# A two-sample decoder stack in one launch: residual add of the cross attention on VectorE, a second reload of the exponential table, and a new order of the steps

## The chip, the cores and the metric

The kernel runs on the 8 cores of one Trainium2 chip. Each core handles two of the sixteen samples and never talks to another core. The metric is the device time in microseconds of the slowest core, as a median over executions.

## The reference

A sample is 128 rows of 256 features. It goes through a causal self attention (16 heads of 16), a cross attention over a context of 128 rows, two local layers (8 heads of 64, rotary factors, l2-normalised queries and keys) and, inside each of the two, a gated two-layer MLP. Cut to its skeleton, it computes:

```
x = x + self_attn(layernorm(x))
x = x + cross_attn(layernorm(x), ctx)          # with b_q, b_k, b_v, b_o
h = layernorm(x)
for l in range(2):
    q, k, v = split(shift_token(h) @ wqkv[l])  # l2norm, scale, rotary
    h = h + local_attention(q, k, v) @ wo[l]
    g = layernorm(shift_token(h)) * ln_g[l] + ln_b[l]
    a, b = split(g @ w1[l] + b1[l])
    h = h + (a * gelu(b, exact)) @ w2[l] + b2[l]
x = x + h
```

All data and matmuls are f32, apart from the causal mask.

## The kernel before

Everything of one sample fits in one tile of 128 partitions, so nothing is tiled over rows. Each core holds two samples, 0 and 1, and each sample has four PSUM banks of its own, B[0] to B[3] (in the profile they show as `pair`). Work moves between the engines through semaphores: TensorE multiplies and transposes into a bank, ScalarE or VectorE reads the bank into SBUF, GpSimd does small elementwise work (`rn` and `rstd` by a power, `share`, sums with biases).

The order of the work is written out by hand in the text `ORDER`: a list of steps such as `0: scores 1`, where the number ahead is the sample. Every engine walks the whole list from top to bottom and issues only the steps that it has a function for. An engine therefore never overtakes within its own list: a step that waits holds up everything behind it on that engine, of both samples. In the names of steps the numbers are the phase (0 self attention, 1 cross attention, 2 and 3 local attention) or the MLP or local layer (0, 1), and then the quad, group or tile.

Steps that the prediction speaks of:

- `residual`: TensorE adds `XB` (the rows plus the output bias) into the bank of the cross output projection, by a matmul with the identity. `output projection 1 0` and `1 1` then accumulate on it.
- `statistics 2`, `normalise 2`: the layer norm between the cross attention and the first local layer. `deviations n` is GpSimd's reciprocal square root for statistics n. `rows_before` says where statistics and normalisation read.
- `add n`: VectorE takes an output projection out of its bank (`add 1` is that of the cross attention).
- `transpose rows n` (TensorE), `read rows n` (ScalarE, two copies into `xL` for a local layer), then `project heads l g` and `project values l`.
- `squares l g` (ScalarE, `sq`), `rotate`, `sums`, `add keys`, `normalise keys` (VectorE), `key norms`, `query norms` and `add queries` (GpSimd), and `transpose heads l g` (TensorE): the path from a projection of heads to the transposed heads.
- `exponential table` and `gelu table`: a 128x1 activation into `spare`, whose result nobody reads. It makes ScalarE hold the table of that function; a load is put ahead of an activation where its function needs another table than the last one.
- `rotary factors` and `pad` on GpSimd. SyncE's queue waits for `padded` before it starts the weights of the second layer.

The exponentials of a quad are four activations, with the row sum read out behind each; `gates` are the gelus of a first-layer tile.

## Time and profile before

| | |
|---|---|
| median of 3 runs | 145.57 us (145.42 to 145.95) |
| the profiled execution, its own time | 144.9 us |
| its span on the slowest core (core 5) | 142.9 us |
| spans of the 8 cores | 142.0 to 142.9 us |
| busy: TensorE, VectorE, ScalarE, GpSimd | 92%, 64%, 55%, 32% |
| granted TensorE clock | 1.0 of full speed on all cores |

The span runs from the first to the last instruction of a core; the execution's own time has 2.0 us around it. A busy share of 92% says that TensorE has something in its pipeline nearly all the time, not that it is at its peak there: the ends of matmuls are modelled, and a short wait ahead of a transposition hides in the modelled end of the one before.

### The profile page before, as it was taken

Reading aid. Unit: us, or ns where it says so; the run is one execution under the profiler, and the core shown is the slowest. Engines: PE = TensorE matmul, PEld = TensorE weight load, DVE = VectorE, ACT = ScalarE, POOL = GpSimd, SP = SyncE. Lnnn points to the kernel's source line nnn. Section 1 sums busy time; section 2 is a strip of 40 time slices with the busy share of each in tenths; the row PEclk is TensorE's granted clock in tenths of the full one; section 3 lists DMA queues with packets and bytes.
Section 4 is the critical chain, followed back from the end, with each engine's and each line's share of the span. In section 5 each row is a group of like instructions: output and inputs, shape, how many; then the busy total and the mean of one; then the engine's idle time right before and its main releaser. Section 6 shows DMA issues by size and latency. Waiting matters only on the chain.

```text
span 142.9 us, 3557 instructions; the slowest of 8 cores (142.0 to 142.9 us)
## 1 busy us (share of the span) xinstructions
PE 131.2 (92%) x984; PEld 102.7 (72%) x984; DVE 90.9 (64%) x240; ACT 79.2 (55%) x297; POOL 46.1 (32%) x85
## 2 busy tenths in 40 slices
PE   5969998998799899998999999999997898999991
PEld 4666866976666586856676999996783576899990
DVE  0324889887998749988536463289429954754251
ACT  2212899932999424468986231443499378531361
POOL 7110000205930214866824210029305733450000
PEclk9999999999999999999999999999999999999999
DMA  2899942399600000000059995000000000000002
GB/s 61 174 307 341 268 92 62 129 226 303 197 5 5 2 5 0 0 0 0 5 143 318 253 297 189 0 2 0 5 0 0 0 7 0 0 0 0 5 0 73
DMA packets 7585, 12.41 MB, mean 87 GB/s; under 512 B 2364, under 2 KB 6672, under 8 KB 7056
## 3 DMA queue, kind: packets, MB, share of 16 engines
q1 hardware_dynamic: 7136, 12.06, 29.8%
q8 instruction: 9, 0.15, 0.5%
q10 hardware_dynamic: 432, 0.13, 0.4%
q14 instruction: 8, 0.07, 0.2%
HBM read 11.93 MB, written 0.26 MB: 85 GB/s over the span
## 4 chain that ended last, share of the span: by engine, by line
PE 69%; DVE 7%; ACT 5%; issue 5%; DMA 5%; POOL 4%; SPq 2%; DVEq 0%; ACTq 0%; POOLq 0%
PE pair L871 14%; PE pair L830 12%; PE pair L880 7%; PE pair L815 6%; DMA w_self<-in_w_self 5%; ACT probs L1158 4%; PE pair L744 3%; POOL rots_sin L1277 2%; PE pair L732 2%; PE pair L845 2%; PE pair L631 2%; PE pair L797 2%; PE pair L785 2%; PE pair L624 2%; PE pair L741 2%
## 5 line engine op out<-in xcount | busy, mean ns | idle before, releaser
L1158 ACT ACTIVATE probs<-pair,negmax 128x128 f32<-128x128 f32 x64 | 23.2, 437 | 6.3 <-DVE negmax L987 6.3
L830 PE MATMUL pair<-w_qkv,xL 128*128 128x256 f32 (+1 forms) x80 | 22.3, 423 | 0.0
L871 PE MATMUL pair<-hT,w 128*128 128x128 f32 (+1 forms) x176 | 22.0, 275 | 0.0
L871 PEld LDWEIGHTS pair<-hT,w 128*128 128x128 f32 (+1 forms) x176 | 21.4, 190 | 0.7 <-issue 0.2
L1284 POOL TENSOR_TENSOR rn<-ss,minus_half 128x4 f32<-128x4 f32 x16 | 16.6, 1042 | 13.8 <-DVE ss L1048 13.8
L1208 ACT ACTIVATE gate<-pair,b 128x128 f32<-128x128 f32 (+1 forms) x24 | 8.7, 368 | 16.1 <-PE pair L871 16.0
L830 PEld LDWEIGHTS pair<-w_qkv,xL 128*128 128x128 f32 x80 | 14.6, 190 | 4.0 <-issue 2.4
L1158 ACT ACTIVATION_READ_ACCUMULATOR probs<-pair,negmax 128x1 f32 x64 | 17.2, 277 | 0.0
L1239 POOL COPY share<-rec 128x128 f32<-128x128 f32 (+1 forms) x16 | 5.5, 344 | 30.9 <-DVE rec L1001 30.9
L1158 ACT ACTIVATE probs<-pair,negmax,rn 128x128 f32<-128x128 f32 x32 | 14.3, 467 | 0.1
L1087 DVE SCALAR_TENSOR_TENSOR heads_T<-pair,b,gate 128x128 f32<-128x128 f32 x20 | 6.9, 349 | 10.6 <-ACT gate L1208 10.6
L987 DVE TENSOR_REDUCE negmax<-pair 128x4 f32<-128x512 f32 x16 | 10.5, 680 | 2.2 <-PE pair L720 2.0
L1231 POOL TENSOR_TENSOR rstd<-vare,minus_half 128x1 f32<-128x1 f32 x10 | 5.5, 553 | 18.0 <-DVE vare L921 18.0
L880 PE MATMUL pair<-w,heads_T 128*128 128x256 f32 x40 | 10.8, 380 | 0.0
L1008 DVE COPY pT<-pair 128x512 f32<-128x512 f32 (+1 forms) x16 | 9.3, 610 | 0.6 <-PE pair L748 0.3
L1191 ACT ACTIVATE sq<-pair 128x512 f32<-128x512 f32 x8 | 4.8, 600 | 7.9 <-PE pair L830 7.8
L1289 POOL TENSOR_TENSOR wide<-wide 128x256 f32<-128x256 f32 x8 | 5.9, 735 | 9.6 <-DVE wide L1058 9.5
L815 PE MATMUL pair<-wo_loc,oT 128*128 128x256 f32 x32 | 8.5, 393 | 0.2
L1055 DVE TENSOR_TENSOR wide<-pair,rots 128x512 f32<-128x512 f32 x8 | 5.5, 686 | 4.6 <-ACT sq L1191 4.5
L1179 ACT COPY scale<-pair 128x128 f32<-128x128 f32 (+1 forms) x16 | 5.7, 359 | 4.6 <-PE pair L765 2.7
L1199 ACT COPY heads_T<-pair 128x512 f32<-128x512 f32 x8 | 4.7, 586 | 6.5 <-PE pair L845 6.5
L1015 DVE TENSOR_TENSOR oT<-pair,scale 128x128 f32<-128x128 f32 (+1 forms) x16 | 5.7, 353 | 3.7 <-ACT scale L1179 3.2
(124 smaller groups left out, 260.4 us busy)
## 6 DMA issues: line engine op xcount, KB each, us to landing
w_qkv<-in_w_qkv SPq DMA_DIRECT2D x2, 1536.0 KB, 10.5
w<-in_w SPq DMA_DIRECT2D x2, 1386.0 KB, 11.9
w<-in_w SPq DMA_DIRECT2D x2, 640.0 KB
wo_loc<-in_wo_loc SPq DMA_DIRECT2D x2, 512.0 KB, 7.4
w_self<-in_w_self SPq DMA_DIRECT2D x3, 256.0 KB, 5.6
w_cross<-in_w_cross SPq DMA_DIRECT2D x1, 768.0 KB, 7.3
X<-in_x SPq DMA_DIRECT2D x2, 128.0 KB, 4.2
C<-in_ctx SPq DMA_DIRECT2D x2, 128.0 KB, 6.3
```

What stands on the lines that cost most here:

```text
L815: last = pe.matmul(m.B[PROJ_BANK[phase]][:, 0:D], m.oT[:, t, :], w[:, t, :], start=t == 0 and phase != CROSS, stop=t == tiles - 1)
L830: last = pe.matmul(bank[:, at:at + width], m.xL[:, k, :], w_qkv[l][:, k, col:col + width], start=k == 0, stop=k == KT - 1)
L871: last = pe.matmul(bank[0:n, at:at + P], w_1[l][:, k, col:col + n], m.hT[:, k, :], start=k == 0, stop=k == KT - 1)
L880: last = pe.matmul(m.B[2][:, 0:D], m.hid[f], w_2[l][:, f, :], start=f == 0, stop=f == FT - 1)
L987: dve.tensor_reduce(m.negmax[j][:], m.B[j].rearrange("p (h c) -> p h c", h=QUAD), AX.X, ALU.max, negate=True).then_inc(m.s_negmax_ready, 1)
L1008: dve.tensor_copy(m.pT[j][:, 0:heads].rearrange("p h c -> p (h c)"), m.B[bank][:, 0:heads * P]).then_inc(read, 1)
L1015: dve.tensor_tensor(m.oT[:].rearrange("p t c -> p (t c)")[:, at:at + n], m.B[OUT_BANK[phase][g]][:, 0:n], m.scale[:, at:at + n], ALU.mult) ...
L1087: dve.scalar_tensor_tensor(m.hid[f][0:nf, :], bank[0:nf, 0:P], b_1[0:nf, l, 0, f:f + 1], m.gate[f % 3][0:nf, :], ALU.add, ALU.mult).then_i ...
L1158: last = act.activation(m.probs[j][:, h, :], block, ACT.Exp, scale=scale, bias=m.negmax[j][:, h:h + 1], accum_out=m.rsum[:, at:at + 1])
L1208: act.activation(m.gate[f % 3][0:nf, :], bank[rows, at:at + P], ACT.Gelu, bias=b_1[rows, l, 1, f:f + 1]).then_inc(m.s_gate_ready, 1)
L1284: pool.tensor_tensor(m.rn[:, g, w], m.ss[:, g, w], minus_half[:, 0:QUAD], ALU.pow).then_inc((m.s_rq_ready, m.s_rk_ready)[w], 1)
L1289: pool.tensor_tensor(m.ra[g][:, 0:HALF], m.ra[g][:, 0:HALF], m.rb[g][:, 0:HALF], ALU.add).then_inc(m.s_q_ready, 1)
```

## The change

Four things change in the code. The matmul `residual` is gone, and the cross output projection starts its bank itself, behind a wait for the bank to have been read. `add 1` on VectorE, which was a copy out of the bank, becomes a sum of the bank and `XB`. `statistics 2` waits for that sum and reads `X` in SBUF, where it had read the bank as soon as the projection was done; `normalise 2` reads `X` too. And `ORDER` is another list of the same steps (without `residual`), among which the table steps stand elsewhere: behind the gelus of sample 1's first MLP there are now an exponential, a gelu and again an exponential one, and the one behind the last gelu of the kernel is gone.

```diff
             def project_out(m, phase, g):
...
+                if phase == CROSS:
+                    pe.wait_ge(m.s_pT_ready[PROJ_BANK[CROSS]], CROSS + 1)
...
-                                     start=t == 0 and phase != CROSS, stop=t == tiles - 1)
+                                     start=t == 0, stop=t == tiles - 1)
...
-            def residual(m):
-
-                pe.wait_ge(m.s_xb_ready, 1)
-                pe.wait_ge(m.s_pT_ready[PROJ_BANK[CROSS]], CROSS + 1)
-                pe.matmul(m.B[PROJ_BANK[CROSS]][:, 0:D], ident[:], m.XB[:], start=True, stop=False)
...
             def statistics(m, n):
...
-                    dve.wait_ge(m.s_proj_bank, CROSS + 1)
+                    dve.wait_ge(m.s_added, ADD_CROSS)
...
-                pieces = [rows_before(m, n)] if n <= LN_LOCAL else [m.Y[:, 0:P], m.B[2][:, 0:P]]
+                pieces = [m.X[:]] if n <= LN_LOCAL else [m.Y[:, 0:P], m.B[2][:, 0:P]]
...
             def add_back(m, phase):
...
-                    dve.tensor_copy(m.X[:], m.B[PROJ_BANK[CROSS]][:, 0:D]).then_inc(m.s_added, 1)
+                    dve.wait_ge(m.s_xb_ready, 1)
+                    dve.tensor_tensor(m.X[:], m.B[PROJ_BANK[CROSS]][:, 0:D], m.XB[:], ALU.add).then_inc(m.s_added, 1)
```

Of the list `ORDER`, two lines of the stretch behind the first MLP of sample 1:

```diff
-0: add keys 1 1, add queries 1 1, gelu table 1
+0: exponential table 1, read heads 1 0, add queries 1 1, add keys 1 1
```

What the new list does to the engines shows in their own rows. The first place is TensorE at the end of the cross attention. In the names, the last number is the sample and the one ahead of it the buffer: `pT2_1` is buffer 2 of sample 1. L785 is `attend`, L765 `transpose shares`, L617 `transpose rows`, L824 `residual`, L815 `output projection`, L830 a projection of the first local layer. Before:

```order
L785 MATMUL pair1_1<-pT2_1,Vc_1 32x128 x4
L785 MATMUL pair1_1<-pT3_1,Vc_1 32x128 x4
L765 MATMUL pair0_1<-ident,share_1 128x128
L617 MATMUL pair1_0<-ident,C_0 128x128 x2
L824 MATMUL pair0_1<-XB_1,ident 128x256
L815 MATMUL pair0_1<-wo_cross,oT_1 128x256 x2
L830 MATMUL pair0_0<-w_qkv0,xL_0 128x256 x4
L830 MATMUL pair1_0<-w_qkv0,xL_0 128x256 x4
L617 MATMUL pair1_1<-ident,C_1 128x128 x2
L830 MATMUL pair1_0<-w_qkv0,xL_0 128x512 x2
L830 MATMUL pair0_1<-w_qkv0,xL_1 128x256 x4
```

The same place of the changed kernel (its line numbers are 15 to 21 lower here: L768 `attend`, L748 shares, L600 `transpose rows`, L800 `output projection`, L809 a local projection):

```order
L748 MATMUL pair0_1<-ident,share_1 128x128
L768 MATMUL pair1_1<-pT2_1,Vc_1 32x128 x4
L768 MATMUL pair1_1<-pT3_1,Vc_1 32x128 x4
L600 MATMUL pair1_0<-ident,C_0 128x128 x2
L800 MATMUL pair0_1<-wo_cross,oT_1 128x256 x2
L809 MATMUL pair0_0<-w_qkv0,xL_0 128x256 x4
L809 MATMUL pair1_0<-w_qkv0,xL_0 128x256 x4
L600 MATMUL pair1_1<-ident,C_1 128x128 x2
L809 MATMUL pair0_1<-w_qkv0,xL_1 128x256 x4
```

`residual` is gone, the shares are transposed ahead of the last two `attend`, and sample 0's projection of values no longer stands between the transposed rows of sample 1 and the first projection that reads them.

The second place is ScalarE between the last gelus of the first MLP and the exponentials of the second local layer. `spare` is a table step, `gate` a gelu, `xL` `read rows`, `sq` `squares`, `probs` the exponentials, `Vl` the local values. Before:

```order
L1208 ACTIVATE gate2_1<-pair0_1,b_1 42x128
L1213 ACTIVATE spare<-warm 128x1
L1195 COPY Vl_0<-pair1_0 128x512
L1199 COPY heads_T_0<-pair1_0 128x512
L1121 COPY xL_1<-pair0_1 128x128
L1122 COPY xL_1<-pair0_1 128x127
L1158 ACTIVATE probs0_0,rsum_0<-pair0_0,negmax0_0,rn_0 128x128 x4
L1191 ACTIVATE sq_1<-pair0_1 128x512
L1191 ACTIVATE sq_1<-pair1_1 128x512
L1158 ACTIVATE probs1_0,rsum_0<-pair1_0,negmax1_0,rn_0 128x128 x4
```

And now:

```order
L1188 ACTIVATE gate2_1<-pair0_1,b_1 42x128
L1193 ACTIVATE spare<-warm 128x1
L1179 COPY heads_T_0<-pair0_0 128x512
L1193 ACTIVATE spare<-warm 128x1
L1101 COPY xL_1<-pair0_1 128x128
L1102 COPY xL_1<-pair0_1 128x127
L1179 COPY heads_T_0<-pair1_0 128x512
L1193 ACTIVATE spare<-warm 128x1
L1171 ACTIVATE sq_1<-pair0_1 128x512
L1138 ACTIVATE probs0_0,rsum_0<-pair0_0,negmax0_0,rn_0 128x128 x4
L1171 ACTIVATE sq_1<-pair1_1 128x512
L1138 ACTIVATE probs1_0,rsum_0<-pair1_0,negmax1_0,rn_0 128x128 x4
```

The table step behind the gelus was a gelu one; the three that stand there now are exponential, gelu and exponential. The first squares of sample 1 stand ahead of the exponentials, not behind them.

The third place is GpSimd around the cross attention's start: L1239 is `spread shares`, L1257 `add bias` of the self attention's output, L1231 `deviations`, L1275 and L1277 `rotary factors`. Before:

```order
L1239 COPY share_1<-rec_1 128x128
L1257 TENSOR_TENSOR XB_1<-X_1,b_o 128x256
L1231 TENSOR_TENSOR rstd_1<-vare_1,minus_half 128x1
L1257 TENSOR_TENSOR XB_0<-X_0,b_o 128x256
L1275 TENSOR_TENSOR rots0<-rot,qks 128x64
L1277 TENSOR_TENSOR rots_sin0<-rot,qks 128x4x32 x2
```

And now (L1219 shares, L1255 and L1257 rotary factors, L1230 `pad`, L1237 `add bias`, L1211 `deviations`; of the four pairs of rotary rows the last stands here):

```order
L1255 TENSOR_TENSOR rots1<-rot,qks 128x64
L1257 TENSOR_TENSOR rots_sin1<-rot,qks 128x4x32 x2
L1230 MEMSET w_20 128x256
L1230 MEMSET w_21 128x256
L1237 TENSOR_TENSOR XB_1<-X_1,b_o 128x256
L1211 TENSOR_TENSOR rstd_1<-vare_1,minus_half 128x1
```

All rotary factors and both pads stand ahead of sample 1's `add bias` and `deviations 1` now; before, the factors came behind them and the pads in the first local attention.

## Rows read from the trace of the kernel before

**Rows 1.** The page: busy time, share and instructions of each engine.

```profile
PE 131.2 (92%) x984; PEld 102.7 (72%) x984; DVE 90.9 (64%) x240; ACT 79.2 (55%) x297; POOL 46.1 (32%) x85
```

**Rows 2.** Busy us by stretch: PE, PEld, DVE, ACT, POOL, granted clock, DMA.

```profile
34.90:47.50 12.60, 11.40 (x104) 7.80 (x103) 11.19 (x25) 12.53 (x71) 6.00 (x17) 1.00 0.24 77
...
96.60:103.40 6.80, 6.80 (x47) 4.75 (x45) 4.98 (x12) 2.75 (x7) 4.67 (x5) 1.00 0.01 2
107.00:124.20 17.20, 15.22 (x109) 10.25 (x108) 12.35 (x33) 12.54 (x39) 8.91 (x13) 1.00 0.01 1
124.20:140.00 15.80, 15.78 (x117) 14.74 (x116) 7.21 (x23) 5.88 (x14) 2.00 (x3) 1.00 0.01 1
```

**Rows 3.** The chain that ended last, 107 to 114 us: start, us, what.

```profile
107.18 0.61 ACT sq L1191
...
109.52 1.06 POOL rn L1284
...
113.00 0.85 DVE wide L1070
...
113.99 0.63 PE pair L845 x4
```

**Rows 4.** ScalarE in order of time: start, us, line, operation, idle before.

```profile
76.95 0.37 ACT L1179 COPY scale<-pair 128x256 f32<-128x256 f32 x1 [1.02 <-PE pair L769]
77.34 1.28 ACT L1213 ACT_TABLE_LOAD   x1
...
103.43 1.28 ACT L1158 ACT_TABLE_LOAD   x1 [0.33 <-DVE negmax L994]
...
106.48 1.30 ACT L1191 ACTIVATE sq<-pair 128x512 f32<-128x512 f32 x2
```

**Rows 5.** TensorE in order of time, the second local attention.

```profile
116.50 1.99 PE L815 MATMUL pair<-wo_loc,oT 128*128 128x256 f32 x8
```

**Rows 6.** The chain that ended last, residual matmuls and a VectorE add.

```profile
32.73 0.43 DVE X L1037
33.25 0.44 DVE bn L916
...
42.46 0.67 PE pair L824 x2
...
50.12 0.49 PE pair L824 x2
```

**Rows 7.** ScalarE in order of time, self and cross attention.

```profile
20.75 0.34 ACT L1179 COPY scale<-pair 128x128 f32<-128x128 f32 x1
...
21.85 0.37 ACT L1158 ACTIVATE probs<-pair,negmax 128x128 f32<-128x128 f32 x1
...
38.06 0.45 ACT L1127 COPY Vc<-pair 128x128 f32<-128x128 f32 x2
```

**Rows 8.** TensorE's transposition of sample 1's rows, first local layer.

```profile
54.82 0.38 PE L617 MATMUL pair<-ident,C 128*128 128x128 f32 x2
```

**Rows 9.** ScalarE's second copy of those rows.

```profile
55.51 0.27 ACT L1122 COPY xL<-pair 128x127 f32<-128x127 f32 x1
```

**Rows 10.** GpSimd in order of time.

```profile
29.75 0.29 POOL L1239 COPY share<-rec 128x128 f32<-128x128 f32 x1 [2.04 <-DVE rec L1001]
...
34.37 0.55 POOL L1231 TENSOR_TENSOR rstd<-vare,minus_half 128x1 f32<-128x1 f32 x1 [0.29 <-DVE vare L921]
...
35.57 0.37 POOL L1275 TENSOR_TENSOR rots<-rot,qks 128x64 f32<-128x64 f32 x1
...
39.21 0.87 POOL L1277 TENSOR_TENSOR rots_sin<-rot,qks 128x128 f32<-128x128 f32 x2
...
71.10 0.56 POOL L1250 MEMSET w<- 128x256 f32 x2
```

**Rows 11.** The last factors' loads: issues on SyncE's queue, us to landing.

```profile
L576 SPq DMA_DIRECT2D qks<-in_k_scale x2: 429/434/438, 22.7 to 23.7; - x2
...
DMA to landing us min/median/max: 4.2/4.5/4.7
```

411 lines of the change are left out of this document (196 added, 215 removed).

## Prediction

> **What bounds the kernel now.** I read the page first. TensorE is busy for 131.2 of the span's 142.9 us [rows 1], more than any other engine by 40 us, and its granted clock is 1.00 in every stretch [rows 2], so no part of the time is a lowered clock. But a mean of 92% hides different stretches, so the second view is busy time by stretch. From 124.2 to 140.0 us, the second MLP, TensorE is busy for 15.78 of 15.80 us: nothing but less TensorE work makes that shorter. From 107.0 to 124.2, the second local attention, it is busy for 15.22 of 17.20, the loosest stretch of all, and its modelled ends hide more. From 34.9 to 47.5, the cross attention, ScalarE is busy for 12.53 of 12.60: there the exponentials set the pace and TensorE follows [rows 2]. The third view, the chain that ended last, says what the loose stretch waits for. TensorE's transposition of sample 1's second group of heads starts at 113.99, and behind it, back to 107.18, stand no matmuls: ScalarE's squares, then VectorE and GpSimd in turns [rows 3]. ScalarE's own list shows why the squares are late. The exponential table is loaded at 103.43 for 1.28 us, the load is directly ahead of the exponentials that need it, and both squares of sample 1 are queued behind these, at 106.48 [rows 4]. TensorE issues in order, so with it sample 0's output projection, five steps further down its list, starts only at 116.50 [rows 5].
>
> **The change part by part.** I go by the profile's own time, 144.9 us, and add the 0.67 us by which the median, 145.57, lies above it at the end. Times below are on the clock of the profile before.
>
> *Self attention.* ScalarE reads the shares from 20.75 to 21.09 and starts sample 1's exponentials at 21.85, with a copy that waits for TensorE between the two [rows 7]. The new order has the exponentials directly behind the shares. They can start at about 21.15: minus 0.7. That ScalarE is what the next stretch hangs on makes me count all of it.
>
> *Cross attention.* The two copies of sample 1's context values, 0.45 us in the middle of ScalarE's full stretch [rows 7], move ahead of it: minus 0.4. The residual matmuls cost TensorE 0.67 us for sample 0 and 0.49 for sample 1 on the chain [rows 6]. The first lies in ScalarE's full stretch and gives back nothing; the second stands right ahead of sample 1's output projection, where TensorE has all it needs: minus 0.5. The sum on VectorE takes what the copy took (an add from a bank takes 0.43 us), but it now stands ahead of the statistics, which start 0.52 us after it [rows 6]. For sample 0 the attends of sample 1 cover that, and for sample 1 the projections of sample 0, which fill most of the time from 50.61, the residual's end [rows 6], to 54.82 [rows 8]. I cost it at 0; with the cover gone it is 0.52 us a sample.
>
> *GpSimd.* Rotary factors and pads now stand ahead of sample 1's `add bias` and `deviations 1`. The factors take from 35.57 to 40.08, 4.5 us, and a pair of pads 0.56 [rows 10]. They can start when the last share is spread (29.75 before, about 28.3 now) and the scales have landed: the last is issued at 23.7 and lands 4.5 later, 28.2 [rows 11]. So they end near 33.4, `add bias` and `deviations` follow to about 34.7, against 34.92 before [rows 10]: 0. If GpSimd starts them only at 30.05, as the share before allows, they are 1.5 us later, and behind them wait sample 1's normalisation and its transposed rows on TensorE. What SyncE's queue has behind the pads, the second layer's weights, starts at about 34 rather than at 71.7, the end of the pads [rows 10]. They queue behind the first layer's, so nothing that is needed sooner waits for them: 0 as well.
>
> *First local layer.* TensorE's transposition of sample 1's rows starts at 54.82, and ScalarE's second copy of them ends at 55.78 [rows 8, 9]. Before, a projection of values of sample 0 stood in that gap. In the new order sample 1's projection of heads comes straight after: 0.96 us, less the 0.22 of the transposition, plus about 0.1 to start: plus 0.8. The rest of that attention has the same waits in another order; laid out with the same durations it comes out even.
>
> *The table loads.* The last gelu is now followed by an exponential, a gelu and again an exponential step, with copies between them. Each changes the function, so I expect three loads where one was: 3 times 1.28 and 0.1 for the step itself, 4.1 us. ScalarE is idle there for 6.80 less 2.75, 4.05 us, of 96.6 to 103.4 [rows 2], and the load at 103.43 goes. Laid out in order: last gelu to 98.2 (its matmul comes earlier now), load to 99.6, heads of sample 0 to 100.3, load to 101.7, rows of sample 1 to 102.2, heads to 102.7, load to 104.1, first squares of sample 1 to 104.8, exponentials from 104.8, against 104.7 before. The two wasted loads fill idle time and cost 0.1 us, which I leave out.
>
> Here a rule can be weighed. Before the load at 77.34 ScalarE ends a copy at 77.32, and the load takes 1.28 [rows 4]: nothing beside the load is seen. The Trainium skill, page "ScalarE: Activation LUTs", section "What ACT_TABLE_LOAD costs", has 1.38 us of drain on top of the same 1.28 for every switch. By that rule the three would take 4.1 us more than laid out here. I go by the row.
>
> *What the loads' place gives.* Sample 1's first squares end at 104.8 and not at 107.1, so VectorE rotates and sums group 0 while the exponentials run. The second squares end near 107.4, and VectorE comes to group 1's rotation at about 109.7. GpSimd's power for the keys takes 1.06 [rows 3] and its sum of the queries follows, to about 111.9. The transposition of heads that started at 113.99 [rows 3] then starts at 112.0: minus 2.0, and all that TensorE has behind it moves up, the output projection at 116.50 first [rows 5]. From there both chains have the same parts, down to the second MLP, which is TensorE's own work in both [rows 2].
>
> Sum: minus 0.7, 0.4, 0.5, plus 0.8, minus 2.0: minus 2.8 us. 144.9 less 2.8 is 142.1, and with 0.67 a median of 142.8 us.
>
> *Bounds.* No row has the whole of the new order, so each term is bounded by its neighbours. The self attention's term lies between 0 and 0.76 (21.85 less 21.09), the residual's between 0 and 1.16, the rows' between 0.2 and 1.0. The squares' term lies between 0.9 (VectorE and GpSimd take as long per group as before and only the head start of part of a group is left) and 3.0 (the waits behind 113.99 shrink as well, since sample 1's exponentials stop queueing behind sample 0's shares). The best ends together (0.76, 0.4 and 1.16 less, 0.2 more, 3.0 less) give a median of 140.4, the worst (1.0 more, 0.9 less) 145.7.
>
> **The rivals.**
>
> *The gain at the squares is lost again.* VectorE and GpSimd are in order too. Sample 1's scaled maximum waits for GpSimd's query norms, 1.06 us each [rows 3], and sample 0's outputs queue behind it on VectorE. Then the transposition comes earlier but the output projection does not, and only part of the first four terms and 0.3 of the last is left: 144.9 less 1.1, a median of 144.5. For it: 12.35 us of VectorE's work in 17.2 [rows 2] is not little. Against it: the squares are late by queueing, not by work.
>
> *GpSimd's factors stand in the way.* They start at 30.05, sample 1's cross attention starts 1.5 us later, and ScalarE's full stretch has a hole: 142.8 plus 1.3, 144.1.
>
> *Table loads on the path: slower.* If a load holds ScalarE for longer than its row shows, by once its length, all three delay the squares and the exponentials of both samples, by 3.8 us in full, since the idle time is used up at 104.8. That gives 142.8 plus 3.8, 146.6. It decides from 3.5 us of delay on (2.8 plus 0.73). The 1.02 us of idle time ahead of 76.95 are put down to TensorE, not to a load [rows 4], and the copy and the load touch: I give it little. The rule of the Trainium skill named above, page "ScalarE: Activation LUTs", would make it 4.1 us and 146.9.
>
> *The change does nothing.* The chain is so full of other waits that they fill every hole: 145.5. The stretch 124.2 to 140.0 speaks for it, but only there.
>
> **How the numbers follow.** The forecast, 141.2 to 143.8, has a chance of 0.53; the squares' gain lost 0.20; GpSimd in the way 0.10; nothing 0.08; slower by the loads or otherwise 0.09. Half a percent, 0.73 us, is what a measurement of this kernel can tell from no change; so faster is below 144.84. From the forecast, GpSimd's case and 0.15 of the lost gain: 0.78. Within half a percent: the rest of the lost gain and the case of nothing, 0.13. Slower: 0.09. The range reaches from 140.8, near the best ends, to 145.2, which leaves the slower case, most of the case of nothing and little else outside.
>
> **What would show it.** In the profile of the changed kernel: six loads of tables, three of them between the gelus of the first MLP and the exponentials behind, of 1.28 us each and with no gap of their own; sample 1's first squares in that stretch ahead of the exponentials of sample 0; the stretch between the two MLPs about 2 us shorter and TensorE idle for less than 1.98 us in it; sample 1's exponentials of the self attention about 0.7 us nearer to the shares; a TensorE wait of about 0.8 us for `xL` in the first local layer, new; `padded` passed at about 34 us. The prediction is wrong if the second local attention is as long as before, if ScalarE idles behind a table load, or if TensorE stands in front of sample 1's cross rows for GpSimd.

## The result: 0.6% slower where 1.9% faster was forecast

| | before | after |
|---|---|---|
| median | 145.61 us (145.02 to 146.86, 12 runs) | 146.62 us (145.19 to 161.59, 12 runs) |
| ratio of after to before | | 1.0061, 95% interval 1.0034 to 1.0088 |
| the profiled execution, its own time | 144.9 us | 145.76 us |
| spans of its 8 cores | 142.0 to 142.9 us | 142.4 to 143.9 us |

The forecast was 142.8 us (140.8 to 145.2), and faster. The time lies outside the range, on the side that had a chance of 0.09. Ratios leave out executions in which one die (four of the eight cores) ran over 1% longer than the other at a lowered clock, or which lay over 1.5% above the kernel's fastest, while medians hold them, which is why some stand near 150 or 160 us.

The page of the changed kernel, core 2, has nearly the same busy times as before [rows 1]: no engine got much more work.

```profile
PE 131.2 (91%) x980; PEld 101.3 (70%) x980; DVE 90.3 (63%) x240; ACT 80.2 (56%) x298; POOL 46.9 (33%) x85
...
L1193 ACT ACT_TABLE_LOAD x6 | 7.7, 1283 | 2.6 <-issue 2.5
```

So the difference is in the waits. The slowest core alone misleads here, so I read the same steps of TensorE on all eight cores of a profile. The table has, of one profiled execution of each kernel, the median over its cores of the time at which TensorE starts a step. No core of either has a lowered clock. Both executions are among the faster ones of their kernels (144.9 and 145.76 us), so the table shows what the order does, and not the whole 0.6%.

| start of (us) | before | after |
|---|---|---|
| first projection of the self attention | 7.31 | 8.25 |
| scores of the self attention, sample 0 | 12.44 | 12.78 |
| scores of the cross attention, sample 0 | 32.65 | 32.92 |
| scores of the cross attention, sample 1 | 38.83 | 39.51 |
| first projection of the first local layer | 51.04 | 51.55 |
| first MLP | 79.10 | 80.16 |
| output projection, second local layer | 116.15 | 116.56 |
| second MLP | 123.90 | 124.31 |
| the end of the last matmul | 139.62 | 140.11 |

From the first MLP to the output projection, 37.05 us become 36.43 (sums of the medians of each core's steps, as for all steps below): 0.62 won. Ahead of that, 1.06 us are lost. I go through it in order.

**The start.** TensorE in order of time, core 2 (start, us, engine, line, what, idle before it and what ended that):

```profile
7.95 2.02 PE L607 MATMUL pair<-xT,w_self 128*128 128x128 f32 x16 [1.05 <-DMA w_self<-in_w_self]
```

The new order projects sample 0's queries first, and their weights are the second part that SyncE's queue loads; the keys' are the first. That wait is 1.05 us here; on no core of before are more than 0.3 us shown ahead of the first projection. TensorE of before waits too, but further on, for the values' weights, the third part. Core 5 of before:

```profile
7.33 2.02 PE L624 MATMUL pair<-xT,w_self 128*128 128x128 f32 x16 [0.30 <-DMA w_self<-in_w_self]
10.44 1.10 PE L631 MATMUL pair<-w_self,xT 128*128 128x256 f32 x4 [1.09 <-DMA w_self<-in_w_self]
```

So the first projection starts 0.94 us later and the scores only 0.34.

In a second profile of the changed kernel (`after_again`, core 6) the wait ahead of the first projection was 1.79 us, and here the clock comes in. TensorE's row, and three stretches (start and end, length, busy us of PE, PEld, DVE, ACT and POOL, then granted clock, DMA share, GB/s):

```profile
9.09 3.37 PE L607 MATMUL pair<-xT,w_self 128*128 128x128 f32 x16 [1.79 <-DMA w_self<-in_w_self]
```

```profile
7.20:10.80 3.60, 1.81 (x9) 1.74 (x9) 0.94 (x4) 0.13 (x1) 0.39 (x1) 0.68 0.98 295
10.80:14.40 3.60, 3.42 (x20) 2.75 (x20) 1.44 (x3) 0.98 (x4) 0.15 (x1) 0.84 1.05 311
14.40:18.00 3.60, 3.60 (x32) 2.71 (x32) 1.79 (x3) 1.21 (x7) 0.00 (x0) 1.00 0.94 291
```

The sixteen matmuls take 3.37 us and not 2.02. The granted clock of 0.68 and 0.84 in two stretches is a mean of time at full speed, 2.4 GHz, and time at 1.2 GHz, and before it fell TensorE had waited for the weights. The mean over this core's span is 0.988 and its span 144.8 us. A core pays about 1.6 us for such a fall: over all 12 executions of the changed kernel, 73 spans of cores with a full clock have a median of 142.9 us and 18 with a mean clock near 0.988 have 144.55. The metric is that of the slowest of eight cores, so one such core is enough. Core by core, at a full clock, the two kernels are nearly equal: where both ran in one call (that of `after_again`), the medians are 143.2 us for the changed kernel and 143.0 for the one before.

**Self attention.** The exponentials do stand directly behind the shares (on core 2 the shares' copy starts at 20.36 and the exponentials at 20.50), and still the step from sample 1's scores to sample 0's cross scores is 14.10 us where it had been 14.16. VectorE on core 2 shows where the gain goes:

```profile
25.68 0.61 DVE L1002 COPY b_v<-b_rows 64x256 f32<-64x256 f32 x2 [0.96 <-DMA b_o<-in_b_o]
```

This is `spread bias`, which waits for a load. In the list it now stands ahead of sample 0's two output projections of the self attention, where it had stood behind them, and all that VectorE has to do behind it waits too. On the cores whose load has landed (1, 3, 5 and 6, no wait shown) the step takes 13.81 to 13.95 us; with a wait of 0.37 to 0.42 it takes 14.25 to 14.33, and here, with 0.96, 14.86. Before, 0.42 us of this wait on core 0 cost nothing: 14.16. So the new order is worth 0.2 to 0.35 us in this stretch, and each us of this wait takes about one back.

**GpSimd.** The rotary factors, pads, `add bias` and `deviations` of sample 1, core 2:

```profile
29.12 0.29 POOL L1219 COPY share<-rec 128x128 f32<-128x128 f32 x1
30.66 0.32 POOL L1255 TENSOR_TENSOR rots<-rot,qks 128x64 f32<-128x64 f32 x1 [1.25 <-DMA qks<-in_k_scale]
...
35.05 0.57 POOL L1230 MEMSET w<- 128x256 f32 x2
35.57 0.73 POOL L1237 TENSOR_TENSOR XB<-X,b_o 128x256 f32<-128x256 f32 x1
36.26 0.55 POOL L1211 TENSOR_TENSOR rstd<-vare,minus_half 128x1 f32<-128x1 f32 x1
```

Behind it, TensorE's transposition of sample 1's rows waits for 1.03 us:

```profile
37.47 0.41 PE L600 MATMUL pair<-ident,xn 128*128 128x128 f32 x2 [1.03 <-DVE xn L922]
```

The chain that ended last has the reason in one row, the scales' way to SBUF:

```profile
24.06 6.46 DMA qks<-in_k_scale
```

6.46 us, where [rows 11] had 4.2 to 4.7. The factors start at 28.65 to 30.66 us over the eight cores. On the two above 30 sample 1's cross scores are 0.4 and 0.55 us late, on the others not. It can be more. In the profile of `after_again`, core 0, TensorE waits longer at the same place, and its clock falls there:

```profile
36.89 0.41 PE L600 MATMUL pair<-ident,xn 128*128 128x128 f32 x2 [1.45 <-DVE xn L922]
```

```profile
36.00:39.60 3.60, 2.10 (x12) 1.92 (x13) 2.74 (x6) 2.74 (x16) 0.23 (x1) 0.83 0.93 279
39.60:43.20 3.60, 3.60 (x30) 2.84 (x29) 2.35 (x5) 2.61 (x15) 0.29 (x1) 0.69 1.02 323
```

This core's step between the two cross scores takes 8.80 us for the usual 6.57.

**Cross attention.** The scores of sample 1 stand 0.39 us further behind those of sample 0 (median step 6.18 to 6.57), where I had expected 0.4 less. ScalarE on core 0 of the changed kernel, whose scores of sample 0 start at 33.04:

```profile
35.39 0.43 ACT L1107 COPY Vc<-pair 128x128 f32<-128x128 f32 x2 [4.95 <-PE pair L614]
35.71 0.38 ACT L1138 ACTIVATE probs<-pair,negmax 128x128 f32<-128x128 f32 x1
```

and on core 0 of the kernel before, whose scores start at 32.43:

```profile
34.42 0.37 ACT L1158 ACTIVATE probs<-pair,negmax 128x128 f32<-128x128 f32 x1 [3.81 <-DVE negmax L987]
```

The copies of `Vc` did move ahead of the exponentials, as forecast. But there they wait for a projection of TensorE that ends behind the scores, and the exponentials wait with them: 2.67 us behind the scores and not 1.99.

**First local layer.** The wait that I had foreseen stands where it should, and the step from the first projection to the MLP grows from 28.08 to 28.61:

```profile
57.15 1.10 PE L809 MATMUL pair<-w_qkv,xL 128*128 128x256 f32 x4 [0.72 <-ACT xL L1102]
```

**Tables and squares.** ScalarE, core 2, from the last gelu of the first MLP:

```profile
100.03 0.36 ACT L1188 ACTIVATE gate<-pair,b 42x128 f32<-42x128 f32 x1
100.41 1.28 ACT L1193 ACT_TABLE_LOAD   x1
101.70 0.20 ACT L1193 ACTIVATE spare<-warm 128x1 f32<-128x1 f32 x1
101.92 0.59 ACT L1179 COPY heads_T<-pair 128x512 f32<-128x512 f32 x1
102.52 1.28 ACT L1193 ACT_TABLE_LOAD   x1
...
105.08 1.28 ACT L1193 ACT_TABLE_LOAD   x1
...
106.78 0.60 ACT L1171 ACTIVATE sq<-pair 128x512 f32<-128x512 f32 x1 [0.20 <-PE pair L809]
...
109.57 0.60 ACT L1171 ACTIVATE sq<-pair 128x512 f32<-128x512 f32 x1 [0.43 <-PE pair L809]
```

Three loads of 1.28 us, each with the next instruction 0.01 to 0.02 us behind it. The squares wait for TensorE, not for ScalarE's queue. TensorE's side of it, and the two steps whose times I had forecast:

```profile
107.48 1.99 PE L809 MATMUL pair<-w_qkv,xL 128*128 128x256 f32 x8
...
115.12 0.66 PE L824 MATMUL pair<-ident,wide 128*128 128x128 f32 x4
...
117.66 1.99 PE L800 MATMUL pair<-wo_loc,oT 128*128 128x256 f32 x8
```

This core came to the first MLP at 81.21, core 5 of before at 79.44. Counted from there, the first squares start 25.57 us on where they had started at 27.04 [rows 4], 1.5 us earlier. The second squares, which had followed at once, start at 28.36, some 0.7 later than before. The transposition of the second heads is at 33.91 for 34.55 [rows 3]: 0.64 us won. The second MLP is TensorE's alone as before [rows 2]:

```profile
107.00:124.20 17.20, 16.22 (x118) 11.33 (x119) 12.29 (x33) 14.11 (x46) 7.92 (x11) 1.00 0.00 1
124.20:140.00 15.80, 15.80 (x120) 14.77 (x119) 7.25 (x23) 5.01 (x14) 3.38 (x5) 1.00 0.00 1
```

### The profile page after: what moved, and what is told of

It is laid out like the page before. It is cut to its first block, busy times and chain, and to the rows that moved or that the text cites. A ratio compares the mean times of both kernels' runs of the same rounds, so it can differ in the third digit from the quotient of the medians.

```text
span 143.9 us, 3552 instructions; the slowest of 8 cores (142.4 to 143.9 us)
## 1 busy us (share of the span) xinstructions
PE 131.2 (91%) x980; PEld 101.3 (70%) x980; DVE 90.3 (63%) x240; ACT 80.2 (56%) x298; POOL 46.9 (33%) x85
## 4 chain that ended last, share of the span: by engine, by line
PE 52%; SPq 15%; ACT 10%; issue 6%; DVE 5%; POOL 5%; DMA 4%; DVEq 0%; ACTq 0%; POOLq 0%
PE pair L850 14%; PE pair L809 12%; ACT probs L1138 9%; PE pair L859 7%; DMA qks<-in_k_scale 4%; PE pair L800 4%; SPq L554 3%; SPq L550 3%; PE pair L715 3%; PE pair L824 3%; SPq L552 2%; POOL rots_sin L1257 2%; PE pair L724 2%; PE pair L780 2%; SPq L545 2%
## 5 line engine op out<-in xcount | busy, mean ns | idle before, releaser
L809 PE MATMUL pair<-w_qkv,xL 128*128 128x256 f32 (+1 forms) x80 | 22.4, 425 | 0.7 <-ACT xL L1102 0.7
L1138 ACT ACTIVATION_READ_ACCUMULATOR probs<-pair,negmax 128x1 f32 x64 | 18.0, 285 | 0.0
L809 PEld LDWEIGHTS pair<-w_qkv,xL 128*128 128x128 f32 x80 | 14.6, 190 | 4.6 <-issue 3.0
L1219 POOL COPY share<-rec 128x128 f32<-128x128 f32 (+1 forms) x16 | 5.8, 361 | 35.1 <-DVE rec L980 35.1
L1211 POOL TENSOR_TENSOR rstd<-vare,minus_half 128x1 f32<-128x1 f32 x10 | 5.5, 550 | 18.9 <-DVE vare L900 18.9
L800 PE MATMUL pair<-wo_loc,oT 128*128 128x256 f32 x32 | 8.5, 393 | 0.4 <-DVE oT L994 0.2
L727 PE MATMUL pair<-ident,probs 128*128 128x128 f32 x48 | 7.2, 276 | 0.6 <-ACT probs L1138 0.6
```

The source lines that it names most:

```text
L727: last = pe.transpose(m.B[j][:, h * P:(h + 1) * P], m.probs[j][:, h, :], ident[:])
L800: last = pe.matmul(m.B[PROJ_BANK[phase]][:, 0:D], m.oT[:, t, :], w[:, t, :], start=t == 0, stop=t == tiles - 1)
L809: last = pe.matmul(bank[:, at:at + width], m.xL[:, k, :], w_qkv[l][:, k, col:col + width], start=k == 0, stop=k == KT - 1)
L1138: last = act.activation(m.probs[j][:, h, :], block, ACT.Exp, scale=scale, bias=m.negmax[j][:, h:h + 1], accum_out=m.rsum[:, at:at + 1])
```

## The experiments

Two theories at first. **W**: TensorE begins with the projection whose weights come second, waits, and on some cores its clock falls; that is the slower time. **G**: GpSimd's factors and pads in front of sample 1's deviations are. Later: are the terms of my sum independent, so that the good ones can be had without the bad? All ratios are to the kernel before, run on the same chip. Runs in different calls compare less well: the changed kernel itself had 1.0061 in one and 1.0084 in another.

### Undoing single parts of the new order

`after_again` is the changed kernel a second time. 

> The changed kernel itself, as the yardstick for the runs beside it. 1.006 of before (0.9 us slower), as measured; its second local attention as long as before. If this run of it is at 1.000 or below, the difference to be explained is smaller than noise between sets of runs.

Measured: 1.0084 (1.0038 to 1.013), median 147.77 us. The slower time comes again in another call, and the profile showed the lowered clock of core 6 above.

`pool_back` moves GpSimd's steps back:

```diff
-0: rotary factors
 1: read transposes 0 2, transpose shares 0 1
...
-0: pad
 1: statistics 1, add bias 0, context value projection
 0: maximum 1 0
 1: deviations 1, context key projection
+0: rotary factors, pad
```

> The changed kernel with rotary factors and pad on GpSimd moved behind deviations 1 of sample 1, where the factors stood before. Theory G (GpSimd waits for the scales' load, which lands at up to 30.5 us on the slowest core, and 6.2 us of factors, pads, bias sum and power then stand ahead of sample 1's normalisation): deviations of sample 1 end near 35.0 instead of 36.8, all behind it moves up, 1.0 to 1.5 us faster than the changed kernel, 0.996 to 1.000 of before. Theory S (the three table loads on ScalarE are what costs): no more than 0.3 us. Theory R (the sum on VectorE in series with the statistics): no change.

Measured: 1.0057 (1.0025 to 1.0089), median 146.41, where theory G expected 0.996 to 1.000. The late cores of the cross attention are gone (6.56 or 6.57 us for the step on all eight), and the ratio is 0.27% under the control's, less than the intervals can tell. Its one lowered core had fallen at the start. In the executions that the ratios hold, G is a part, but not the larger one; what it does in the others is told under `q_load_first`. Factors and pads moved together, so the share of each is not known.

`one_load` leaves out the gelu step and the second exponential step between the gelus and the exponentials:

```diff
-1: gelu table 0, transpose rows 3
+1: transpose rows 3
...
-1: exponential table 1
```

> The changed kernel without the gelu step and the second exponential step behind sample 1's first MLP, so that one exponential load stands there and two less loads in all. Theory G: 0.3 to 0.6 us faster than the changed kernel, since rows of sample 1 were copied at 104.14 to 104.57 with their transposition done at 103.9, and the first squares waited for the third load only 0.2 us. Theory S: 1.0 us or more faster, back to before. Theory R: no change.

Measured: 1.0091 (1.0052 to 1.013), median 147.04. Four loads where the changed kernel has six, and the steps from the first MLP to the second are the same to 0.01 us (11.88, 10.89 and 13.67 us for 11.88, 10.88 and 13.67). The page of `one_load`:

```profile
L1192 ACT ACT_TABLE_LOAD x4 | 5.1, 1283 | 2.6 <-issue 2.5
```

The two loads cost nothing in the profile, and the ratio is no better than the control's: that the loads lie on the path is ruled out.

`all_four` does both, moves `spread bias` behind `statistics 1`, and puts sample 0's `project values 0` back ahead of sample 1's first projection of heads:

```diff
-0: read outputs 0 1, spread bias, output projection 0 0
+0: read outputs 0 1, output projection 0 0
...
 1: transpose rows 2, read rows 2
+0: project values 0
 0: sums 0 0
```

> The changed kernel with four of its placements mended at once: factors and pads behind deviations 1 of sample 1, one exponential load instead of three, spread bias behind statistics 1 (VectorE stood 0.96 us ahead of it for a load), and sample 0's projection of values back between the transposed rows of sample 1 and the projection that reads them. Theory G with the other waits as separate terms: minus 1.2, minus 0.4, minus 0.4, minus 0.5, so 2.0 to 2.5 us faster than the changed kernel and 0.988 to 0.994 of before. If the terms hide each other, 1.2 us and 0.998. If a moved wait only turns up later on the same chain, 0 to 0.5 us.

Measured: 1.0123 (1.0054 to 1.0193), median 147.61 of 6 executions, where 0.988 to 0.994 was expected. With so few executions and so wide an interval it says only that nothing was gained. With `spread bias` moved, the step to the cross scores is 14.00 to 14.03 us on all eight cores: no wait for the load, but 0.2 us above the 13.8 of the cores that had none. The values fill the gap, but the first local layer takes 28.78 us, not less than 28.61. Repairs at places where a wait showed did not give the time back, so the start was next.

### The start

`keys_first` swaps only sample 0's two projections in the changed kernel:

```diff
-0: project self queries
+0: project self keys
 1: statistics 0
-0: project self keys, self queries, masks
+0: project self queries, self queries, masks
```

> The changed kernel with one swap: TensorE projects sample 0's keys first and its queries second, as before, so that it waits for the weights that are loaded first. Theory W (at the start TensorE stands 1 to 2 us for the queries' weights; on some cores its granted clock then falls for some us, and the slowest core counts): hardly a core with a mean clock of 0.988, first scores near 12.4 instead of 12.8 us, 0.6 to 1.2 us faster than the changed kernel, 0.998 to 1.002 of before. Theory G (GpSimd and the loads of the scales make the loss): no more than 0.3 us faster, and as many cores at 0.988 as before the swap.

Measured: 1.0026 (0.9993 to 1.006), from 7 of 12 executions. Two of 56 cores have a mean clock below 0.995, and the first scores start at 12.25 us, as theory W expects. The ratio is 0.35% and 0.58% below those of the changed kernel's two runs, with intervals that overlap.

`keys_pool` is that with `pool_back` and `one_load`. 

> The changed kernel with the keys first, with rotary factors and pads behind deviations 1 of sample 1, and with one exponential load. Theory W with G as a second, smaller term on those cores where the scales land late: 0.2 to 0.6 us less than with the keys first alone, 0.994 to 0.999 of before. Theory W alone: the same as the keys first alone. Theory G alone: as the run that moved the factors without the swap, 1.005.

Measured: 0.9988 (0.9967 to 1.0009), median 145.48: as fast as the kernel before. The cross scores of sample 0 start no earlier than in the changed kernel, 32.86 us, though the projections start 0.63 us earlier: `spread bias` waits for its load on seven of eight cores, up to 1.46 us.

`q_load_first` swaps the two loads instead, so that the queries' weights come first and are also used first:

```diff
-            sp.dma_start(w_self[:, :, D:2 * D], a["w_self"][:, :, D:2 * D]).then_inc(ld_self_k, 16)
             sp.dma_start(w_self[:, :, 0:D], a["w_self"][:, :, 0:D]).then_inc(ld_self_q, 16)
+            sp.dma_start(w_self[:, :, D:2 * D], a["w_self"][:, :, D:2 * D]).then_inc(ld_self_k, 16)
```

> The changed kernel with its order as it is, but with the queries' weights issued on SyncE's queue ahead of the keys'. It takes the same wait away from the other side: theory W expects the same as of the keys first, within 0.3 us, and no clock of 0.988; if the order of the two projections itself cost something, it would stay at 1.006 or above.

Measured: 1.0073 (1.0047 to 1.0099), from 4 of 9 executions. The wait ahead of the first projection is gone, and 2 of 32 cores have a lowered clock, but the time is what the rival expected, an order of the two projections that costs something itself. `best_q_first` and `keys_late_load` below speak against the order and for the wait; these four executions decide nothing. The profile (an execution of 150.45 us) shows another cause of long times. TensorE and GpSimd on core 0, the load, and TensorE's stretches:

```profile
40.38 0.66 PE L600 MATMUL pair<-ident,xn 128*128 128x128 f32 x2 [4.22 <-DVE xn L922]
...
33.58 0.32 POOL L1255 TENSOR_TENSOR rots<-rot,qks 128x64 f32<-128x64 f32 x1 [4.45 <-DMA qks<-in_k_scale]
...
23.52 9.93 DMA qks<-in_k_scale
```

```profile
36.00:39.60 3.60, 0.16 (x2) 0.00 (x0) 0.00 (x0) 1.26 (x8) 3.60 (x10) 0.85 0.91 301
39.60:43.20 3.60, 2.21 (x9) 1.87 (x10) 2.63 (x6) 2.06 (x12) 0.12 (x1) 0.50 0.93 316
43.20:46.80 3.60, 3.60 (x31) 2.92 (x29) 2.18 (x6) 2.52 (x15) 0.29 (x1) 0.70 1.00 332
```

The last scale lands 9.93 us after its issue, the factors and all behind them wait, TensorE stands for 4.22 us and goes on at a lowered clock. The step between the two cross scores takes 12.28 us for 6.57, and the span is 148.6 us. Core 6 of the same profile waits for 1.24 us there and falls to 0.79 and 0.74. That is theory G, and it is not rare. Take all spans of cores, in every execution, whose mean clock is 0.96 or more:

| | spans of cores | 147.0 us or longer |
|---|---|---|
| factors ahead of `deviations 1` of sample 1: `after`, `after_again`, `one_load`, `keys_first`, `q_load_first`, `warm_bridge` | 530 | 22, in 20 of 69 executions |
| factors behind it: the other eleven kernels | 904 | 1 |
| the kernel before, in four calls | 968 | 0 |

None of those 20 executions enters a ratio, so the ratios leave out the worst of what GpSimd's new place costs. That the scales' load is behind the long spans is shown for the cores that were profiled, and for the rest it is the likeliest reading.

`before_q_first` is the mirror: the old kernel, queries projected first. 

> The kernel before, in its old order and with the residual on TensorE, with only the two projections swapped: queries first, so that it waits for the later load. Theory W: cores at 0.988 appear as in the changed kernel, one to three in an execution, and it is 0.6 to 1.2 us slower than before, 1.004 to 1.009. If the swap alone is harmless: 1.000 and no lowered clock.

Measured: a median of 161.52 us of 7 executions. Only one of them (146.06 us) could enter a ratio, and it has two cores at a clock of 0.988. No ratio can be given.

`keys_late_load` separates the wait from the order. It is the old kernel with the two loads swapped, as in `q_load_first`, and the keys still projected first. TensorE's order is untouched. 

> The kernel before with one edit on SyncE's queue: the queries' weights are loaded ahead of the keys', while TensorE still projects the keys first. So TensorE starts with the projection whose weights come second, without any change of its own order. Theory W (the idle time lowers the clock): some 12 to 40 of 96 cores below a mean clock of 0.995 and a ratio of 1.004 to 1.010. Rival (the order of the projections on TensorE, whatever the loads): at most 4 of 96, and only the later start, 0.3 to 0.6 us, ratio 1.002 to 1.004.

Measured: 1.004 (1.0011 to 1.0069), from 6 of 12 executions, and 17 of 48 cores below 0.995: what theory W expected. Its profile has two cores at 0.988. TensorE on core 3, and its stretches:

```profile
8.46 3.65 PE L624 MATMUL pair<-xT,w_self 128*128 128x128 f32 x16 [1.39 <-DMA w_self<-in_w_self]
```

```profile
7.20:10.80 3.60, 2.34 (x11) 2.37 (x12) 0.94 (x4) 0.00 (x0) 0.31 (x1) 0.68 0.99 288
10.80:14.40 3.60, 3.60 (x23) 2.73 (x26) 1.44 (x3) 1.14 (x4) 0.24 (x1) 0.85 1.10 327
```

`warm_bridge` is the changed kernel with the wait filled by matmuls nobody needs:

```diff
-0: exponential table 0, statistics 0, deviations 0, normalise 0, own pairs, transpose rows 0, warming 1, read rows 0
+0: exponential table 0, statistics 0, deviations 0, normalise 0, own pairs, transpose rows 0, warming 5, read rows 0
```

> The changed kernel with four more warming matmuls (128x256, some 0.44 us each) between the transposed rows of sample 0 and the projection of its queries, so that TensorE has work until about 8.6 us while it waits for the queries' weights. Nothing else is changed: the queries are still projected first and their weights still come second. Theory W (the idle time ahead of the queries lets the granted clock fall on some cores): cores with a mean clock below 0.995 become as rare as in the kernel before (under 2 of 100 core spans, where the changed kernel had 14 of 80), and the median falls by the price of the slowest core, from 146.6-147.8 to 145.9-146.3, ratio 1.002 to 1.005, although TensorE starts the projection up to 0.35 us later. Rival (the order of queries and keys itself, or the ends of their projections, makes the clock fall): lowered cores stay at 12 to 25 in 100 and the ratio at 1.006 to 1.009.

Measured: 1.0031 (0.9987 to 1.0075), from 4 of 12 executions. The projection starts at 9.04 us (median over the cores), 0.8 later than in the changed kernel, with no wait shown ahead of it on any core and a granted clock of 1.00 from 7.2 to 14.4 us on all eight. Two of 32 cores are lowered, too few executions to say that the filling cures it.

How often a core's mean clock was below 0.995, in the executions that enter the ratios:

| | spans of cores | below 0.995 |
|---|---|---|
| the first projection's weights come second: `after`, `after_again`, `pool_back`, `one_load`, `all_four`, `before_q_first`, `best_q_first`, `keys_late_load` | 448 | 117 |
| they come first: `before` in four calls | 896 | 9 |
| they come first, in other orders: `keys_first`, `keys_pool`, `code_only`, `local_old`, `old_then_new`, `squares_back`, `residual_back` | 560 | 7 |
| queries first, but no wait ahead of them: `q_load_first`, `warm_bridge` | 64 | 4 |

26% against 1%. Of the 56 executions in the first row, 50 have at least one such core; of the 70 in the third, 5. `keys_late_load` alone has 17 of 48, without any edit on TensorE, so the wait does it, and the order only by way of the wait. The profiles agree: in those of all kernels but `before_q_first` (four of its cores have a mean clock of 0.83), 19 cores show 1.39 us or more ahead of the first projection, and the clock falls behind it on 8 of them; the other 117 cores show less, and it falls there on none. That much of W is shown. What is not: why it takes some cores and not others. Here is core 2 of `one_load`, with a wait of 1.90 us and a full clock:

```profile
8.72 2.02 PE L606 MATMUL pair<-xT,w_self 128*128 128x128 f32 x16 [1.90 <-DMA w_self<-in_w_self]
```

```profile
7.20:10.80 3.60, 2.05 (x17) 1.92 (x17) 0.94 (x4) 0.38 (x1) 0.45 (x1) 1.00 0.98 286
```

### Which terms add up

`code_only` is the old order with the new code: the residual on VectorE, `add 1` directly ahead of `statistics 2`.

```diff
-0: residual, read last transposes 1
+0: read last transposes 1
...
-0: statistics 2
+0: add 1, statistics 2
```

> The order of before, with only the code of the change: the residual matmul is gone, VectorE adds XB, and add 1 stands directly ahead of statistics 2. No table step moves. By my sum the residual of sample 1 gives 0.5 us and nothing is lost: 145.0, ratio 0.9965. Rival: the statistics now wait for the sum, which costs sample 1's rows what the matmul saved: 145.5, ratio 1.000. If the part is itself among the causes of the slower time: 145.9 or more, ratio over 1.002.

Measured: 1.0028 (0.9999 to 1.0057), so no gain of 0.5 us came, and the step from sample 1's cross scores to the first local projection grows from 12.20 to 12.81 us. VectorE and TensorE on core 0 of `code_only`:

```profile
46.59 0.43 DVE L1036 TENSOR_TENSOR X<-pair,XB 128x256 f32<-128x256 f32 x1
...
48.04 0.69 DVE L1009 COPY pT<-pair 128x512 f32<-128x512 f32 x1
...
49.27 0.70 PE L784 MATMUL pair<-pT,Vc 128*32 128x128 f32 x16 [0.82 <-DVE pT L1009]
```

and on core 0 of before:

```profile
47.16 0.69 DVE L1008 COPY pT<-pair 128x512 f32<-128x512 f32 x1
...
48.39 0.66 PE L785 MATMUL pair<-pT,Vc 128*32 128x128 f32 x16 [0.28 <-DVE pT L1008]
```

The add of sample 0 stands in VectorE's queue ahead of sample 1's copies of `pT`, and sample 1's attends wait for these: 0.82 us where it was 0.28. These 0.54 us are most of the 0.61; no run moves the add alone.

`local_old` is `keys_pool` with the first local attention in the order of before (from `project heads 0 0` of sample 0 to its output projection), so sample 1's projection of heads again has values ahead of it:

```diff
 1: transpose rows 2
-0: sums 0 0, squares 0 1, add queries 0 0
+0: project values 0, sums 0 0
+1: read rows 2
```

> The best list of the experiments so far (keys first, GpSimd's factors and pads behind sample 1's deviations, one table load behind the first layer's gelus), with the first local attention, from its first projection of heads to its first output projection, in the order of before. If the longer first local attention (28.6 us from its first heads to the first MLP, where before had 28.1) is a cost of its own, of the wait for sample 1's xL and what follows it: the stretch is back to 28.1 us, and the ratio goes from 0.9988 to 0.995 to 0.996. Rival: TensorE pays the same further on, since it waits there for the same chain: 28.5 us and 0.998 to 1.000.

Measured: **0.993 (0.9902 to 0.9958)**, median 144.88 us, somewhat more than expected. The stretch is back from 28.61 to 28.19 us. This is the fastest kernel of the study, faster than both. Its 0.6% under `keys_pool` is more than the 0.42 us account for; the two ran in different calls.

`old_then_new` is `code_only` up to the first output projection of the first local attention, and the new order, with one table load, behind it. 

> The code of the change and the order of before up to the first output projection of the first local attention; from there the order of the changed kernel with one table load behind the gelus of sample 1. It keeps the one term of my sum that came, the squares ahead of the exponentials (0.6 us between the first MLP and the second local layer's output projection), and none of what was lost ahead of it. Theory: gains and losses are terms that add up, so 0.6 for the squares and 0 to 0.5 for the residual: 144.4 to 144.9, ratio 0.992 to 0.996, faster than both kernels. Rival: the 0.6 is not the order's own but what the late sample 1 of the first half leaves; then the stretch from the first MLP to the output projection is 37.0 us as in before and the ratio is that of the code alone.

Measured: 0.999 (0.9957 to 1.0022), 145.68 us for `code_only`'s 146.22 beside it. It is not the faster kernel that was expected. The stretch from the first MLP to the output projection is 36.22 us for 37.05. The half of the new order that gains does so behind either first half; here the code's 0.6 us are lost ahead of it, where a gain of 0 to 0.5 was expected.

Three kernels take one thing away from `local_old`.

`squares_back`:

```diff
-1: squares 1 0
 0: scores 3 1, exponentials 3 0
+1: squares 1 0
```

> The best kernel so far with one edit: sample 1's first squares stand behind the exponentials of sample 0 again, as in the kernel before; nothing on the other engines moves. If the squares' place is what shortened the second local attention (36.3 us from the first MLP to the output projection, where before had 37.05): back to about 37.0, and the ratio rises from 0.993 to 0.997 to 0.998. Rival: the gain comes from other moves of that stretch (the transposed rows of sample 1, the order of TensorE's projections), and the stretch stays at 36.3 to 36.5 us.

Measured: 1.0016 (0.999 to 1.0041), more than the steps account for; `local_old` ran in another call. The last part of the stretch takes 14.59 us for 13.67: the squares' place is worth 0.92 us, all of what the stretch gains and a little that its other moves lose. TensorE's wait for the second heads on core 0 of `squares_back`:

```profile
112.08 0.63 PE L808 MATMUL pair<-ident,wide 128*128 128x128 f32 x4 [1.12 <-DVE wide L1034]
```

and in `local_old`, core 6:

```profile
111.58 0.63 PE L808 MATMUL pair<-ident,wide 128*128 128x128 f32 x4 [0.20 <-DVE wide L1034]
```

`residual_back` gives TensorE its residual matmul again, in the order of `local_old`:

```diff
-0: read shares 1 1, output projection 1 0
+0: read shares 1 1, residual, output projection 1 0
...
-0: add 1
```

> The best kernel so far with the residual as a matmul again, directly ahead of each sample's output projection, the statistics reading the bank, and add 1 behind them as in the kernel before. In the order of before, the code of the change cost 0.6 us ahead of the first local attention. If the sum ahead of the statistics is a cost in the new order too: 0.3 to 0.6 us faster, 0.989 to 0.991. Rival by my prediction's term (the matmul of sample 1 stands on the path, the sum is covered): 0.5 us slower, 0.996. If both hide: 0.993.

Measured: 0.9973 (0.9946 to 1.0001), 145.38 us, nearest to the rival by the prediction's term. But in its profile the six steps from sample 1's cross scores to the second MLP add up to 84.48 us, for 84.39 in `local_old`. By the steps the residual's move is worth 0.1 us, not 0.5; the rest of the difference between the ratios, taken in two calls whose intervals touch, is not explained.

`best_q_first` projects the queries first, by the edit of `keys_first` turned round. 

> The best kernel so far (local_old, 0.993) with one edit: sample 0's queries are projected ahead of its keys, as in the changed kernel. Theory W (TensorE begins with the projection whose weights land second): the slowest core pays for the later start and for a lowered clock on some cores: ratio 0.998 to 1.001, 0.5 to 0.8 per cent above local_old, with 12 to 40 of 96 cores below a mean clock of 0.995. Rival (the swap has a price only together with the factors on GpSimd or the local layer of the changed kernel): 0.993 to 0.995 and under 5 of 96.

Measured: 1.004 (1.0007 to 1.0073), from 6 of 13 executions, with 13 of 48 cores below 0.995. 1.1% above `local_old`, in another call, for one swap of two projections: its cores at full clock have a median of 142.4 us, 0.2 above `local_old`'s, and those near 0.988 have 144.0.

## Why the prediction was wrong

By its own terms, with what the steps showed:

| term | predicted | measured |
|---|---|---|
| start, the queries' weights | not in the sum | +0.34 at the scores; about +1.6 on a core whose clock falls |
| self attention, exponentials behind the shares | -0.7 | -0.06 in the step that has them; -0.2 to -0.35 on cores where `spread bias` does not wait |
| cross attention, copies of `Vc` | -0.4 | +0.39 |
| cross attention, residual | -0.5 | -0.09 in its step; 0.1 isolated in the new order, +0.6 in the old |
| GpSimd's factors and pads | 0 | 0 on most cores, 0.2 to 0.8 where the scales land late, 2.0, 2.2 and 5.7 where the clock falls too |
| first local layer | +0.8 | +0.53 |
| table loads | 0 | 0 |
| the squares' place | -2.0 | -0.62 in the stretch, 0.92 isolated |

**Most of the miss is in the sizes.** The forecast was 2.8 us faster, and the median came 1.0 us slower. The four gains of the sum (self attention, copies of `Vc`, residual, squares) were put at 3.6 us together; in the steps of the two profiles they are 0.4. These 3.2 us alone take the forecast of 0.981 to about 1.003, and `keys_first` and `keys_pool`, whose first projection has the first load again, are at 1.0026 and 0.9988. The missing term below makes the rest, from about equal to slower.

**A term was missing.** I read [rows 2] as "no part of the time is a lowered clock" and never came back to the clock. I went through the change from the self attention on, and the diff's first lines, the queries ahead of the keys, have no term. Which load comes first stands in the kernel: a load that lands second is a wait, and before had its first projection served by the first load. That a longer wait there also lowers the clock on about a quarter of the cores, and that with eight cores the slowest nearly always is one of them, no row of before shows. It could have been a rival: "the first wait of TensorE gets longer, the clock falls".

**The squares' place was mis-sized, the mechanism was right.** The order of ScalarE's queue matters as I said, and the first squares came 1.5 us earlier. But I let the second squares "end near 107.4" by ScalarE's queue alone. They read a bank that TensorE fills: its projection of the second heads starts at 107.48 and is itself behind a mask and scores in the new list. Only a third of the 2.0 was left. `squares_back` measured 0.92 for the place alone, at my lower bound of 0.9 ("only the head start of part of a group is left"); I had taken the middle.

**Two terms of the cross attention had the wrong sign or size for the same reason.** For the copies of `Vc` I counted the 0.45 us that leave ScalarE's full stretch, and not what the copies wait for in their new place: TensorE's projection of the values. For the residual I named the price, "with the cover gone it is 0.52 us a sample", and took the cover for granted. In the old order it is not there: most of the 0.6 us of `code_only` are VectorE's queue, where the add stands ahead of the other sample's copies, as far as the rows of core 0 show.

**The self attention's term lost to a load.** The new order has the exponentials behind the shares as forecast, but the cross scores of sample 0 start no earlier, 32.92 for 32.65. I counted all 0.7 because ScalarE was what the next stretch hung on. It was not all of it: VectorE's `spread bias` moved too, to a place where its wait for the load of `b_o` counts in full, from 14.86 us for the step with a wait of 0.96 on core 2 of the changed kernel to 16.26 with one of 2.24 on core 5 of `keys_first`. The sum has no term for it.

**What held:** the first local layer's wait (0.72 us, forecast 0.8); three loads of tables, 1.28 us each, at no cost. The Trainium skill, page "ScalarE: Activation LUTs", section "What ACT_TABLE_LOAD costs", would add 1.38 us of drain to each; here the copy at 101.92 starts 0.02 us behind the step of the load before it, and `one_load` gained nothing from two loads fewer. The rival of GpSimd was right as a mechanism and wrong in what makes it: it is not the share before the factors but the landing of the scales, which I took from one core at 4.5 us and which took 6.46 and 9.93 on others. Its price of 1.3 us was for a late start alone; where the clock fell too, a core lost 2.0 to 5.7.

## What to carry to other kernels

Of a new order, price the first place where an engine waits for a load, before anything in the middle: compare the order of first uses with the order in which the loads are issued. When a step is moved ahead, ask which other engine fills what it reads, and when, since its old queue was not its only wait. And where the metric is the slowest of several cores, a wait that varies between cores counts by its worst core, so a term read from one core's trace can be far too small. A step that waits for a load belongs behind the urgent work of its engine: the factors on GpSimd, `spread bias` on VectorE and the first projection on TensorE are three cases of it.

## What the runs showed of the hardware

- TensorE's waits for weights at 7 to 10 us, behind some warming matmuls: where they were 1.39 to 2.43 us long, 8 of 19 profiled cores had one to three stretches of 3.6 us at a granted clock of 0.50 to 0.87 behind them; where they were shorter, none of 117. Cores with a mean clock near 0.988 have spans 1.3 to 1.7 us longer (medians, kernel by kernel). The same happened on three cores in the middle of the kernel, behind waits of 1.24, 1.45 and 4.22 us. The Trainium skill, page "TensorE: Matmul & The Clock Gate", section "The HAM clock gate (the "warmup" mystery)", has a gate that lets through 1.2 or 2.4 GHz by how busy TensorE has been. All these falls stand behind a wait, which agrees; that other cores waited as long at a full clock (1.90 us on core 2 of `one_load`) stays open.
- The same load on the same queue landed in 4.2 to 4.7 us in [rows 11], and in 6.46 and 9.93 us on other cores of other executions.
- Table loads of 1.28 us, with copies between them, had neighbours 0.01 to 0.02 us away.
